# Edge tiles in pairs: two PSUM sums a group in place of four, 110 groups in place of 104

**Profile.** One profiled execution on the slowest core, in us unless ns is written; L12 is line 12 of the kernel. 1 busy time (PEld: TensorE's weight loads), 2 busy tenths in 40 slices (PEclk: granted clock), 3 DMA queues, 4 the chain that ended last, 5 costly groups with the idle time before them and its releaser, 6 DMA issues. The chain is left out here.

```text
span 3837.0 us, 50457 instructions
## 1 busy us (share of the span) xinstructions
PE 3063.2 (80%) x12788; PEld 2278.2 (59%) x12788; DVE 1946.1 (51%) x5343; ACT 1401.4 (37%) x4166; POOL 1372.7 (36%) x1265
## 2 busy tenths in 40 slices
PE   0487776267667635899999389999999989999998
PEld 0343333255555535677777367777777667877876
DVE  8233232499999933222221378888888821121111
ACT  0221111255555411333333156666666522222221
POOL 4067777677777700000000145555555300000000
PEclk9798888699999966899999599999999989999999
DMA  3123333466666620000000354443444300000000
GB/s 126 37 101 116 115 115 112 140 180 181 185 180 180 154 71 0 2 1 0 0 0 1 116 155 115 114 112 109 115 111 112 85 1 7 0 7 5 1 7 7
DMA packets 151240, 304.41 MB, mean 79 GB/s; under 512 B 26460, under 2 KB 100196, under 8 KB 150438
## 3 DMA queue, kind: packets, MB, share of 16 engines
q0 software_dynamic: 66608, 207.25, 19.2%
q1 hardware_dynamic: 84579, 96.52, 7.4%
HBM read 231.16 MB, written 72.51 MB: 79 GB/s over the span
## 5 line engine op out<-in xcount | busy, mean ns | idle before, releaser
L1634 POOL DMA_INDIRECT e_got<-table,e_take x416 | 459.7, 1105 | 1040.3 <-POOLq L1632 940.9
L1218 DVE SCALAR_TENSOR_TENSOR x_nodes<-m_pso,m_weights,x_nodes 125x256 f32 (+1 forms) x400 | 164.1, 476 | 916.9 <-DVEq L1214 916.9
L1369 PE MATMUL m_pso<-mw,m_hid 128*125 128x256 f32 x2400 | 537.2, 382 | 4.0 <-PEq L1366 4.0
L773 POOL DMA_INDIRECT e_x<-table,e_rec x416 | 488.4, 1174 | 142.1 <-issue 112.0
L1360 PE MATMUL m_psh<-m_hT,mw 128*128 128x250 f32 (+1 forms) x1920 | 532.7, 434 | 0.0
L1369 PEld LDWEIGHTS m_pso<-mw,m_hid 128*125 128x125 f32 x2400 | 454.2, 190 | 73.1 <-issue 4.8
L791 PE MATMUL e_pss<-e_msg_a,e_same 128*125 128x256 f32 x832 | 282.9, 425 | 253.5 <-PEq L788 253.5
L600 POOL DMA_INDIRECT edge_records<-pm_rec,pm_put x392 | 376.1, 960 | 236.9 <-POOLq L598 121.4
L1360 PEld LDWEIGHTS m_psh<-m_hT,mw 128*128 128x128 f32 x1920 | 368.0, 193 | 149.5 <-issue 11.2
L727 DVE TENSOR_TENSOR sums<-sums,e_pss 125x256 f32 x832 | 342.7, 412 | 24.1 <-DVEq L1760 17.3
L791 PEld LDWEIGHTS e_pss<-e_msg_a,e_same 128*125 128x125 f32 x832 | 165.0, 208 | 317.1 <-issue 292.2
(11 more groups left out here) (298 smaller groups left out, 4476.1 us busy)
## 6 DMA issues: line engine op xcount, KB each, us to landing
e_rec<-edge_records SPq DMA_DIRECT2D x104, 536.0 KB, 4.4
mw<-in_fW SPq DMA_DIRECT2D x16, 512.0 KB, 10.5
e_x<-table,e_rec POOLq DMA_INDIRECT x416, 3.8
e_got<-table,e_take POOLq DMA_INDIRECT x416
edge_records<-pm_rec,pm_put POOLq DMA_INDIRECT x392, 2.4
table<-sn_row SPq DMA_DIRECT2D x5, 1093.8 KB
mw<-in_eW SPq DMA_DIRECT2D x16, 256.0 KB, 5.2
edge_records<-zero_row SPq DMA_DIRECT2D x1, 3216.0 KB, 38.8
```

The source lines that it names most:

```text
L773: pool.indirect_dma_start(x[e.slot][:, j, :], None, S.table1, bass.IndirectOffsetOnAxis(idx[:, j, D:D + 1], 0)).then_inc(x_in[e.slot], 16)
L1369: ins = nc.tensor.matmul(pso[:, j // 2, (j % 2) * D:(j % 2 + 1) * D], src[:, k, j * P:(j + 1) * P], w[:, e, k, :], start=(k == 0), stop=(k ...
L1634: pool.indirect_dma_start(got[e.slot][:, j, C:C + T2], None, S.table2, bass.IndirectOffsetOnAxis(take[e.slot][:, j:j + 1], 0)).then_inc(go ...
```

**Starting point.**

| what | value |
| --- | --- |
| time, median of 3 runs (lowest, highest) | 3836.12 us (3834.49, 3838.78) |
| the profiled execution's own time, its span | 3838.79 us, 3837.0 us |
| busy share of the span: PE, DVE, ACT, POOL | 80%, 51%, 37%, 36% |
| first edge stage, start of first and of last gather (L773) | 716.6, 1330.7 us |
| second edge stage, start of first and of last gather (L1634) | 2191.1, 3039.9 us |
| busy from 800 to 1300 us: DVE in each 100 us | 94.5 to 95.0 us |
| busy from 2400 to 2800 us (400 us): PE, DVE, POOL | 378.24, 341.52, 216.44 us |
| adding a PSUM result to its bucket (L727), both stages | 832 of 412 ns, 342.7 us |
| shortest gather (L773, L1634) | 942, 940 ns |

**Computes.**

```python
# layer 0 (N = 3125 nodes, 50000 edges, C = 64)
x0, x1 = up0[snd], up1[snd]                          # rows gathered by source node
m0e = tpw[:, 0] * x0 * sh0 + tpw[:, 3] * einsum('ecx,ex->ec', x1, sh1) * inv3
m1e = tpw[:, 1] * x0 * sh1 + tpw[:, 2] * x1 * sh0
msg0 = segment_sum(m0e, rcv, num_segments=n)         # into the destination node
msg1 = segment_sum(m1e, rcv, num_segments=n)
...
# layer 1
h0, h1 = lin(fctp(s0[src], s1[src], sh1))
act = softmax(concat([leaky_relu(h0) @ lsc * INV_MUL, zeros]))
msgs = act * fctp(h0, h1, sh1)
agg = segment_sum(msgs, dst, num_segments=n)
```

**Modification.** A bucket now gets a whole number of pairs of tiles (256 slots), so both tiles of a pair belong to one bucket: 440 tiles in 110 groups. TensorE accumulates the four products of a pair in one PSUM region, VectorE reads two table entries a group and adds two results. In setup the transfer over the tiles past the edges covers 48 tiles, not 24, and is issued after the eight loads of `S.bd`, not before; the scatters that zero the last tiles go over both tiles of each bucket's last pair (50, not 25). Since 110 is no multiple of 4, the loops get remainders.

```diff
-SLOTS = ET + NT - 1
+PL = 2 * L
+SLOTS = 2 * ((EP + NT * (PL - 1)) // PL)
 G = SLOTS // GT
+GP = GT // 2
...
-                sp.wait_ge(s_zrow, 1)
-                sp.dma_start(S.rec[ET * L:SLOTS * L, :].rearrange("(t p) d -> p t d", p=L), bc(zrow[:, :], NT - 1, 1)).then_inc(s_ztiles, 16)
                 sp.wait_ge(s_bd, 1)
                 for half, kinds in enumerate(((("Wup0", "Wup1"), ("Wsc0", "Wsc1")), (("Wup1", "Wup1"), ("Wsc1", "Wsc1")))):
                     for i, (a, b) in enumerate(kinds):
                         sp.dma_start(S.bd[0:C, half, i, 0:C], I[a]).then_inc(S.bd_in, 16)
                         sp.dma_start(S.bd[C:128, half, i, C:128], I[b]).then_inc(S.bd_in, 16)
+                sp.wait_ge(s_zrow, 1)
+                sp.dma_start(S.rec[ET * L:SLOTS * L, :].rearrange("(t p) d -> p t d", p=L), bc(zrow[:, :], SLOTS - ET, 1)).then_inc(s_ztiles, 16)
...
                 for b in range(NT):
-                    pool.indirect_dma_start(S.rec, bass.IndirectOffsetOnAxis(zidx[:, b:b + 1], 0), zrow[:, :], None).then_inc(s_zlast, 16)
-                pool.wait_ge(s_zlast, 16 * NT)
+                    for h in range(2):
+                        pool.indirect_dma_start(S.rec, bass.IndirectOffsetOnAxis(zidx[:, h, b:b + 1], 0), zrow[:, :], None).then_inc(s_zlast, 16)
+                pool.wait_ge(s_zlast, 16 * 2 * NT)
...
-                link(TS(ntile[:, :], pz[7][:, 0:NT], 0.5 / L, 0.5 - 0.5 / L, ALU.mult, ALU.add))
+                link(TS(ntile[:, :], pz[7][:, 0:NT], 0.5 / PL, 0.5 - 0.5 / PL, ALU.mult, ALU.add))
...
-                nc.vector.tensor_copy(zidx[:, :], zf[:, :]).then_inc(s_zidx, 1)
+                nc.vector.tensor_copy(zidx[:, 0, :], zf[:, :])
+                TS(zidx[:, 1, :], zf[:, :], float(L), None, ALU.add).then_inc(s_zidx, 1)
...
-def add_sum(nc, S, pss, e, j, bucket):
+def add_sum(nc, S, pss, e, i, bucket):
 
     to = S.agg[:, bass.ds(bucket, 1), :].rearrange("p a d -> p (a d)")
-    return nc.vector.tensor_tensor(to, to, pss[e.two][0:P, j // 2, (j % 2) * D:(j % 2 + 1) * D], ALU.add)
+    return nc.vector.tensor_tensor(to, to, pss[e.two][0:P, i * D:(i + 1) * D], ALU.add)
+
+
+def turns(eng, lo, hi, body):
+
+    up, down = -(-lo // UNROLL) * UNROLL, hi // UNROLL * UNROLL
+    for c in range(lo, up):
+        body(Turn(0, c))
+    with eng.Fori(up // UNROLL, down // UNROLL) as it:
+        for c in range(UNROLL):
+            body(Turn(it, c))
+    for c in range(down, hi):
+        body(Turn(0, c))
...
                     for j in range(GT):
-                        to = pss[s][0:P, j // 2, (j % 2) * D:(j % 2 + 1) * D]
-                        nc.tensor.matmul(to, same[s][:, j, :], ma[s][:, j, C:C + D], start=True, stop=False)
-                        ins = nc.tensor.matmul(to, same[s][:, j, :], mb[s][:, j, :], start=False, stop=True)
+                        to = pss[s][0:P, (j // 2) * D:(j // 2 + 1) * D]
+                        nc.tensor.matmul(to, same[s][:, j, :], ma[s][:, j, C:C + D], start=(j % 2 == 0), stop=False)
+                        ins = nc.tensor.matmul(to, same[s][:, j, :], mb[s][:, j, :], start=False, stop=(j % 2 == 1))
                     ins.then_inc(sum_ready, 1)
...
                         TS(same[e.two][:, j, :], S.lanes[:, :], ww[:, j, D + 4:D + 5], None, ALU.is_equal)
                     nc.vector.tensor_copy(S.take[:, bass.ds(e.g * GT, GT)].unsqueeze(2), ww[:, :, :].bitcast(I32)[:, :, D:D + 1])
-                    if sums:
-                        done(s_acc)
-                        add_sum(nc, S, pss, b, 1, bucket[1]).then_inc(s_acc, 1)
                     done(s_a)
                     TT(v[:, :, C:D].rearrange("p t (k c) -> p t k c", k=3), bc(m[:, :, 0:C], 3, 2), bc(ww[:, :, D + 1:D + 4], C, 3), ALU.mult)
...
                     TT(q[:, :, :], p[:, :, 0, :], p[:, :, 1, :], ALU.add).then_inc(s_q, 1)
                     if sums:
                         done(s_acc)
-                        add_sum(nc, S, pss, b, 2, bucket[2]).then_inc(s_acc, 1)
+                        add_sum(nc, S, pss, b, 1, bucket[1]).then_inc(s_acc, 1)
                     done(s_q)
                     TT(q[:, :, :], q[:, :, :], p[:, :, 2, :], ALU.add).then_inc(s_sum, 1)
-                    if sums:
-                        done(s_acc)
-                        add_sum(nc, S, pss, b, 3, bucket[3]).then_inc(s_acc, 1)
                     done(s_sum)
                     TT(v[:, :, 0:C], q[:, :, :], ww[:, :, 3 * C:D], ALU.mult).then_inc(msg_ready, 1)
...
-                with dve.Fori(0, G // UNROLL - 1) as it:
+                with dve.Fori(0, (G - 2) // UNROLL) as it:
                     for c in range(2, 2 + UNROLL):
                         body(it, c)
-                body(0, G - 2)
-                body(0, G - 1)
+                for c in range(2 + (G - 2) // UNROLL * UNROLL, G):
+                    body(0, c)
...
-                with pool.Fori(0, G // UNROLL) as it:
-                    for c in range(UNROLL):
-                        e = Turn(it, c)
-                        pool.wait_ge(take_ready, 1)
-                        pool.sem_inc(take_ready, -1)
...
                     for j in range(GT):
-                        o = (j % 2) * D
-                        nc.tensor.matmul(pss[s][0:P, j // 2, o:o + D], same[s][:, j, :], msg[s][:, j, :], start=True, stop=False)
-                        ins = nc.tensor.matmul(pss[s][0:P, j // 2, o + C:o + D], same[s][:, j, :],
-                                               ush[s][:, j, :, :].rearrange("p k c -> p (k c)"), start=False, stop=True)
+                        o = (j // 2) * D
+                        nc.tensor.matmul(pss[s][0:P, o:o + D], same[s][:, j, :], msg[s][:, j, :], start=(j % 2 == 0), stop=False)
+                        ins = nc.tensor.matmul(pss[s][0:P, o + C:o + D], same[s][:, j, :],
+                                               ush[s][:, j, :, :].rearrange("p k c -> p (k c)"), start=False, stop=(j % 2 == 1))
                     ins.then_inc(sum_ready, 1)
...
                     if ahead > 1:
                         whole(nn, y_ready)
-                    if sums:
-                        done(s_acc)
-                        add_sum(nc, S, pss, b, 1, bucket[1]).then_inc(s_acc, 1)
                     done(s_z)
                     nc.vector.reciprocal(Z[:, :], Z[:, :]).then_inc(s_rz, 1)
                     if sums:
                         done(s_acc)
-                        add_sum(nc, S, pss, b, 2, bucket[2]).then_inc(s_acc, 1)
+                        add_sum(nc, S, pss, b, 1, bucket[1]).then_inc(s_acc, 1)
                     done(s_shz)
                     TT(u[:, :, :, :], bc(v[:, :, C:2 * C], 3, 2), bc(shz[:, :, :], C, 3), ALU.mult).then_inc(s_ush, 1)
...
                     dve.sem_inc(c_free, 1)
-                    if sums:
-                        done(s_acc)
-                        add_sum(nc, S, pss, b, 3, bucket[3]).then_inc(s_acc, 1)
                     if ahead > 0:
                         maximum(n)
```

More of the change, by code:

```diff
@@ L125, in setup @@
     S.lanes = sb("lane_numbers", [L, P])
-    S.bucket = sb("bucket_of_tile", [1, SLOTS], I32)
+    S.bucket = sb("bucket_of_pair", [1, SLOTS // 2], I32)
     S.take = sb("source_of_slot", [L, SLOTS], I32)
@@ L132, in setup @@
     S.table2 = nc.dram_tensor("table2", (N, T2), F32, kind="Internal").ap()
-    S.tiles = nc.dram_tensor("tile_buckets", (G, GT), I32, kind="Internal").ap()
-    S.rec = nc.dram_tensor("edge_records", ((SLOTS + NT) * L, RW), F32, kind="Internal").ap()
+    S.tiles = nc.dram_tensor("pair_buckets", (G, GP), I32, kind="Internal").ap()
+    S.rec = nc.dram_tensor("edge_records", ((SLOTS + 2 * NT) * L, RW), F32, kind="Internal").ap()
 def edge_fields(nc, ctx, S):
@@ L167, in rank @@
         spare_i = tb("spare_int", [L, NT], I32)
[L168 to L171, removed]
+        zidx = tb("zero_idx", [L, 2, NT], I32)
+        lane_i, num_i, tile_i = tb("lane_int", [L, P], I32), tb("number_int", [L, 1], I32), tb("pair_int", [G, GP], I32)
+        num, tilef = tb("number", [L, 1]), tb("pair_float", [G, GP])
+        after, bof, boi = tb("past_bucket", [G, GP, NT]), tb("bucket_float", [G, GP]), tb("bucket_int", [G, GP], I32)
         ev = tb("edge_vec", [L, ET, 3])
@@ L218, in _ @@
                 nc.gpsimd.iota(lane_i[:, :], pattern=[[1, P]], base=1, channel_multiplier=0)
-                nc.gpsimd.iota(tile_i[:, :], pattern=[[1, GT]], base=0, channel_multiplier=GT)
-                nc.gpsimd.iota(spare_i[:, :], pattern=[[L, NT]], base=SLOTS * L, channel_multiplier=1)
+                nc.gpsimd.iota(tile_i[:, :], pattern=[[1, GP]], base=0, channel_multiplier=GP)
+                nc.gpsimd.iota(spare_i[:, :], pattern=[[PL, NT]], base=SLOTS * L, channel_multiplier=1)
                 nc.gpsimd.iota(num_i[:, :], pattern=[[0, 1]], base=0, channel_multiplier=1).then_inc(s_iota, 1)
@@ L275, in _ @@
                 TS(empty[:, :], ntile[:, :], 0.0, None, ALU.is_equal)
-                TS(zf[:, :], upto[:, :], float(L), num[:, 0:1], ALU.mult, ALU.add)
```

(78 more changed lines are left out.)

**Forecast.** Three stages grow with group count or padding, none limited by VectorE alone: setup +50, first edge stage (GpSimd's gathers) +10, second edge stage (a loop through TensorE, ScalarE and VectorE) +49, sum +109, or 3945 us, range 3890 to 3980.

**Effect.** Change in run time: +2.1%.

The changed kernel takes 3917.64 us (median of 4 runs, 3916.14 to 3921.93) against 3835.62 us of the kernel before (a fourth run joins the three of the page before): ratio 1.0214, 95% interval 1.0197 to 1.0232, or 82 us more. The profiled execution took 3921.93 us, its span is 3920.2 us.

What follows compares the result with a forecast made beforehand.

Steps and rivals of the forecast that it cites:

- Setup, forecast +50: Setup: 48 tiles zeroed, landing near 89 us, then 50 scatters taking 63 us; stage ends near 154, not 101, about +50 us.
- the landing of the zeroing transfer: Setup: the zeroing transfer, issued some 5 us later for 48 tiles, lands near 10 + 2 x 39.7 = 89 us.
- First edge stage, forecast +10: First edge stage: GpSimd's gathers set the pace; +36 us if unchanged, -39 us at VectorE's new pace; +10 taken.
- Second edge stage, forecast +49: Second edge stage: removed sums stand outside the loop through TensorE, ScalarE and VectorE; six more groups at 8.12 us, +49 us.
- The forecast's strongest way to a faster kernel: Whole kernel: first-stage groups at 5.0 us (-67), second stage at TensorE's 7.7 us (+2), setup only +25: 3796 us; faster 0.04.

**Why the forecast of +109 us came out at +82 us.**

The main cause of the slowdown: the padding adds six groups to a second edge stage that runs at 8.12 us a group whether VectorE adds two sums or four there, +46 us, and 25 scatters to a setup stage that then ends behind GpSimd in place of VectorE, +29 us. Of the 27 us between forecast and measurement 21 lie in setup. The one place where the removed sums pay is the first edge stage, and there the six extra groups take all of it and 8 us more.

- **Setup, forecast +50, measured +28.9: the term that was mis-sized is the landing of the zeroing transfer.** The forecast took a transfer of twice the size to last twice as long, 2 x 39.7 us, and to land near 89 us. It landed 45.0 us after its issue, and the first scatter went out at 56.65 us. The 39.7 us that were doubled held a pause: of the smaller transfer's 3072 packets 2112 had started by 20.3 us and the next one started at 33.0 us. The larger transfer's 6144 packets ran from 14.8 to 55.8 us without one. Without its pause the smaller moved data for 22.3 us, the larger for 41.0, so that time did come near to scaling with the bytes. What made the pause was not tried. The reading of the kernel before was wrong too: 25 scatters 1.26 us apart from 45.05 us would be done near 77 us, not near 88. The third of them took 10.61 us:

```profile
44.35 13.53 DVE L286 SCALAR_TENSOR_TENSOR running_count<-running_count,slot_base,in_bucket 128x392 f32<-128x392 f32 x25 [0.17 <-DVEq L75]
...
48.26 10.61 POOL L233 DMA_INDIRECT edge_records<-zero_row,zero_idx  x1 [0.30 <-issue]
57.79 0.25 DVE L287 TENSOR_TENSOR past_bucket<-tile_float,tiles_upto 104x100 f32<-104x100 f32 x1
...
59.18 0.96 POOL L233 DMA_INDIRECT edge_records<-zero_row,zero_idx  x1 [0.30 <-issue]
```

It ended 0.83 us after the VectorE instruction of 57.79 us, and the next scatter began at 59.18 us; in the changed kernel the second one began at 59.27 us. So a landing 12 us earlier than in the changed kernel had bought the kernel before only two scatters. The rest of the step held: in the changed kernel 50 scatters, mostly 1.26 us apart, go on up to 125 us, while VectorE is done at 101, and the next stage waits for GpSimd and starts at 131 us, not near 154. With 25 scatters that write two rows a lane, same bytes and same long transfer, the kernel took 3891.51 us, 26 us less, and the stage ended as before the change.
- **First edge stage, forecast +10, measured +8.0: the mechanism held, the size was luck.** The forecast read GpSimd's gathers as the pace and said that lighter VectorE work helps only if gathers slow down because VectorE is busy. It gave a range from +36 us (gathers unchanged) to -39 us (VectorE's new pace, taken as 5.25 us a group). They do slow down: a gather went from 1.48 to 1.41 us, a group from 5.92 to 5.62 us. That makes 110 x 5.62 - 104 x 5.92 = +3 us in steady pace; the rest lies at the ends. With the four sums put back in this stage alone the kernel took 3956.71 us, 39 us more, and the mean gather was at 1183 ns again, 1083 in the changed kernel. The +10 was a choice between two bounds, and it came out well by chance. VectorE's assumed pace was too quick: with a gather in four left out the kernel still took 3899.56 us, 18 us less only, at some 5.5 us a group and with no wait for rows.
- **Second edge stage, forecast +49, measured +46.2: held.** A group takes 8.12 us before and after. The same stage takes 50.6 to 51.4 us more than before in the three runs that changed something else, so the 46.2 us of one profile may be off by some 5 us. The forecast saw a loop through TensorE's hidden product, ScalarE's relu and exponentials and VectorE's last step before the next transposes; both removed sums come after that step. That VectorE's sums are not in what sets the pace is shown: its wait for TensorE's sums grew from 0.38 to 1.13 us a group (18.8 and 55.4 us over 49), and with four sums put back in this stage alone the group stayed at 8.12 us and the kernel took 3926.91 us, 9 us more, against some 77 us of added VectorE time. Whether the loop or TensorE alone, busy 378.5 of 400 us there, sets the 8.12 us was not tried.
- **The forecast's strongest way to a faster kernel (3796 us)** asked for gathers 1.25 us apart (1.41 measured), a second stage at 7.7 us a group (8.12) and a setup that adds only 25 us. Only the last came near, with 28.9 us.

**What to carry to other kernels.**

Less work on an engine is worth nothing in a stage where that engine already waits for the others; padding, though, is paid at the stage's full period in every stage that walks the padded list. So price a change of padding by groups x period stage by stage, and only then ask in which stage the saved work lies on the path. Look also at the small set-up work that the padding multiplies: 25 scatters of 1.26 us were a third of this loss, and giving each lane two rows a scatter takes it away. Do not double a transfer's duration before looking whether it moved data all that time.

**What the runs showed of the hardware.**

A gather keeps GpSimd busy 0.945 us when nothing holds it. It is held behind VectorE instructions whose two inputs both lie in SBUF. Timeline of the kernel before, a long one and a short one:

```profile
999.93 0.95 DVE L846 TENSOR_TENSOR e_msg_b<-e_msg_a,e_rec 128x768 f32<-128x768 f32 x1
1000.01 2.03 POOL L773 DMA_INDIRECT e_x<-table,e_rec  x1 [0.30 <-issue]
...
1000.80 0.42 DVE L850 TENSOR_TENSOR e_q<-e_prod 128x256 f32<-128x256 f32 x1
...
1001.14 0.41 DVE L727 TENSOR_TENSOR sums<-sums,e_pss 125x256 f32 x1
...
1005.35 0.41 DVE L727 TENSOR_TENSOR sums<-sums,e_pss 125x256 f32 x1
1005.36 0.95 POOL L773 DMA_INDIRECT e_x<-table,e_rec  x1 [0.30 <-issue]
```

The first begins 0.08 us into a product of two SBUF tensors (L846), which another such instruction (L850) follows. It ends 0.82 us after that one ends (at 1001.22), although a sum from PSUM was already running by then. The second begins with a sum and takes 0.95 us.

All gathers from 850 to 1250 us:

| kernel | gathers | held (over 0.975 us) | mean of the held | mean of the rest |
| --- | --- | --- | --- | --- |
| before | 270 | 175 | 1.30 us | 0.946 us |
| changed | 285 | 88 | 1.39 us | 0.945 us |
| changed, four sums put back in this stage | 268 | 171 | 1.32 us | 0.946 us |

In the first two kernels each held gather ends 0.81 to 0.83 us after the end of an instruction with two SBUF inputs (L832, L834, L850 and L860 before). For 107 of the 175, those behind L834 and L850, a sum from PSUM was running at that moment and did not hold them on. So the mean gather fell from 1.18 to 1.08 us because fewer were held, not because each was held for less. Where a gather begins matters too: in the changed kernel 54 that began within the first 0.04 us of such an instruction and 119 that began within its last 0.12 us were not held. The zeroing scatter of 10.61 us shows the same at a larger size: it ended 0.83 us after the last of 26 VectorE instructions with two SBUF inputs.

The Trainium skill, "SBUF — State Buffer", section "Who interferes with whom", says that a VectorE instruction with two SBUF inputs contends with a GpSimd instruction that reads SBUF, since its second input comes through a read interface that both share, and that the order of issue decides which of the two waits. These rows agree, down to the sums, whose second input is in PSUM. That fewer sums led to shorter gathers is shown by the run that put them back; that they did so by moving the starts of the gathers away from those products is argued from these rows, and no run tried it by itself.
